# Cross-attention with a gated feed-forward: one transpose per head group, stacking copies spread out, store and weight loads reordered

## What was changed

Both parts of a pair's probabilities lie side by side and are transposed by one DMA into one tile. The twelve stacking copies of each half of the queries are issued as three fours, at three places of SyncE's program. The store of the output is issued ahead of the input's transposes, the loads of the output and feed-forward weights after the first pass's other DMAs. On TensorE the product with the values moves from the second to the fourth step of a pair, and O0 is turned first; VectorE and ScalarE follow that order.

```diff
-TURNS = ((("X0", "d"), ("O0", "c"), ("R", "d"), ("S", "d"), ("k", "a")),
+TURNS = ((("O0", "c"), ("X0", "d"), ("R", "d"), ("S", "d"), ("k", "a")),
          (("X1", "d"), ("O1", "c"), ("r", "d"), ("z", "d"), ("m", "a")))
-TURN_AT = {10: "X0", 11: "X1", 13: "O0", 14: "O1", 16: "R", 18: "r", 20: "S", 27: "z", 40: "m", 50: "k"}
+TURN_AT = {6: "O0", 9: "X0", 10: "X1", 13: "O1", 14: "R", 17: "r", 19: "S", 28: "z", 39: "m", 50: "k"}
...
-        p_h, p_l = (wkv_raw[:, n, :].bitcast(F16).rearrange("p (b t) -> p b t", b=2) for n in (2, 6))
-        pt_h, pt_l = (sb(f"pt_{p}", [P, 2, GROUP, P], F16) for p in "hl")
+        p_split = [wkv_raw[:, n, :].bitcast(F16) for n in (2, 6)]
+        p_h, p_l = ([p[:, n * HALF:(n + 1) * HALF] for p in p_split] for n in range(2))
+        pt = sb("pt", [P, 2, 2 * GROUP, P], F16)
...
-                for src, dst in ((p_h, pt_h), (p_l, pt_l)):
-                    sp.dma_start_transpose(dst[:, par, :, :], src[:, par, :]).then_inc(pt_turned[par], 16)
+                sp.dma_start_transpose(pt[:, par, :, :], p_split[par]).then_inc(pt_turned[par], 16)
 
-            def stack_queries(i, on, h):
-                sp.wait_ge(q_hi, 2 * on["a"] + h + 1)
-                sp.wait_ge(*emptied(i, f"Q{h}"))
-                    sp.wait_ge(s_ready, 8 * on["a"] - 4 + 4 * h)
-                for slot, src in enumerate((qf_h, qf_l, qf_h)):
+            def stack_queries(i, on, h, slot):
+                if slot == 0:
+                    sp.wait_ge(q_hi, 2 * on["a"] + h + 1)
+                        sp.wait_ge(s_ready, 8 * on["a"] - 4 + 4 * h)
+                if slot == 1:
+                    j = i if h == 0 else i - 1
+                    sp.wait_ge(*emptied(j, f"Q{h}"))
+                for src in ((qf_h, qf_l, qf_h)[slot],):
                     for j in range(GROUP):
                         sp.dma_start(qt[DH * slot:DH * (slot + 1), j, groups, :], src[DH * j:DH * (j + 1), groups, :]).then_inc(
                             q_stacked[h], 16)
...
                 if at(i, FIRST):
                     key_value_weights()
-                    other_weights()
...
+                if "b" in on:
+                    stack_queries(i, on, 1, 1)
                 turn_probs(on, 0)
+                if "b" in on:
+                    stack_queries(i, on, 1, 2)
                 turn_probs(on, 1)
                 turn_probs(on, 2)
                 if "a" in on:
-                    stack_queries(i, on, 0)
+                    stack_queries(i, on, 0, 0)
                 turn_probs(on, 3)
+                if "a" in on:
+                    stack_queries(i, on, 0, 1)
                 turn_probs(on, 4)
+                if "a" in on:
+                    stack_queries(i, on, 0, 2)
+                if "d" in on and not in_tail(i):
+                    store(i, on)
                 if "n" in on:
...
                     sp.dma_start_transpose(xt_h[:, :, :], xn_h).then_inc(xt_turned, 16)
                     sp.dma_start_transpose(xt_l[:, :, :], xn_l).then_inc(xt_turned, 16)
                 turn_probs(on, 5)
...
-                if "d" in on and not in_tail(i):
-                    store(i, on)
                 turn_probs(on, 6)
...
                 if "a" in on:
-                    stack_queries(i, on, 1)
+                    stack_queries(i, on, 1, 0)
                 turn_probs(on, 7)
...
+                if at(i, FIRST):
+                    other_weights()
...
                 if name in ("O0", "O1"):
-                    pe.wait_ge(o_done, 8 * on["c"] + 8)
+                    pe.wait_ge(o_done, 8 * on["c"] + (4 if name == "O0" else 8))
...
-                    if step % SLOT == 1:
+                    if step % SLOT == 3:
                         times_values(on, step // SLOT)
...
 # VectorE, a pass
                 head_max(on, 1)
                 scale_job(i, 1)
+                if c:
+                    turn_low(i, "O0", ot_h[:, 0:4, :], ot_l[:, 0:4, :])
                 head_out(i, on, 1)
+                if d:
+                    turn_low(i, "X0", x1t_h[:, 0:4, :], x1t_l[:, 0:4, :])
+                    turn_low(i, "X1", x1t_h[:, 4:8, :], x1t_l[:, 4:8, :])
                 query(i, on, 0)
...
-                if d:
-                    turn_low(i, "X0", x1t_h[:, 0:4, :], x1t_l[:, 0:4, :])
-                    turn_low(i, "X1", x1t_h[:, 4:8, :], x1t_l[:, 4:8, :])
                 head_max(on, 2)
-                query(i, on, 1)
-                if c:
-                    turn_low(i, "O0", ot_h[:, 0:4, :], ot_l[:, 0:4, :])
-                    turn_low(i, "O1", ot_h[:, 4:8, :], ot_l[:, 4:8, :])
-                head_out(i, on, 2)
                 if d:
                     route_sum(i, on)
+                if c:
+                    turn_low(i, "O1", ot_h[:, 4:8, :], ot_l[:, 4:8, :])
+                if d:
+                    route_turn(i, on)
+                query(i, on, 1)
+                head_out(i, on, 2)
...
-                if d:
-                    route_turn(i, on)
                 weight_job(i, 2)
-                head_max(on, 3)
                 if d:
                     top_k(i, on)
-                head_out(i, on, 3)
+                head_max(on, 3)
                 if d:
                     gates(i, on)
+                head_out(i, on, 3)
```

More of the change, by code:

```diff
@@ L297, in pairs_behind @@
             if g >= LATE:
-                return 32 * (4 * on["b"] + (g - LATE) // 2 + 1)
-            return 32 * (4 * on["c"] + (8 + g - LATE) // 2 + 1)
+                return 16 * (4 * on["b"] + (g - LATE) // 2 + 1)
+            return 16 * (4 * on["c"] + (8 + g - LATE) // 2 + 1)
         def positive(value):
@@ L393, in turn_probs @@
                     sp.sem_inc(sync_at, 1)
-                for src, dst in ((p_h, pt_h), (p_l, pt_l)):
-                    sp.dma_start_transpose(dst[:, par, :, :], src[:, par, :]).then_inc(pt_turned[par], 16)
-            def stack_queries(i, on, h):
-                sp.wait_ge(q_hi, 2 * on["a"] + h + 1)
-                sp.sem_inc(sync_at, 1)
-                sp.wait_ge(*emptied(i, f"Q{h}"))
-                sp.sem_inc(sync_at, 1)
-                if not isinstance(i, int) or i > 0:
-                    sp.wait_ge(s_ready, 8 * on["a"] - 4 + 4 * h)
-                sp.sem_inc(sync_at, 1)
-                groups = slice(4 * h, 4 * h + 4)
-                for slot, src in enumerate((qf_h, qf_l, qf_h)):
+                sp.dma_start_transpose(pt[:, par, :, :], p_split[par]).then_inc(pt_turned[par], 16)
+            def stack_queries(i, on, h, slot):
+                groups = slice(4 * h, 4 * h + 4)
+                if slot == 0:
+                    sp.wait_ge(q_hi, 2 * on["a"] + h + 1)
+                    sp.sem_inc(sync_at, 1)
+                    if not isinstance(i, int) or i > 0:
+                        sp.wait_ge(s_ready, 8 * on["a"] - 4 + 4 * h)
+                    sp.sem_inc(sync_at, 1)
+                if slot == 1:
+                    j = i if h == 0 else i - 1
+                    sp.wait_ge(*emptied(j, f"Q{h}"))
+                    sp.sem_inc(sync_at, 1)
+                for src in ((qf_h, qf_l, qf_h)[slot],):
                     for j in range(GROUP):
@@ L442, in iteration @@
                     sp.dma_start_transpose(xt_l[:, :, :], xn_l).then_inc(xt_turned, 16)
+                more = "n" in on and (not isinstance(i, int) or i + 2 < TILES)
                 turn_probs(on, 5)
-                if "n" in on:
-                    if not isinstance(i, int) or i + 2 < TILES:
-                        sp.dma_start(x_in[:, :], x[i + 2]).then_inc(x_loaded, 16)
-                if "d" in on and not in_tail(i):
-                    store(i, on)
+                if more:
+                    sp.dma_start(x_in[:, :], x[i + 2]).then_inc(x_loaded, 16)
                 turn_probs(on, 6)
-                more = "n" in on and (not isinstance(i, int) or i + 2 < TILES)
                 if more:
@@ L611, in times_values @@
                     dst = pv_heads[par][:, j, :]
-                    pe.matmul(dst[:, 0:DH + 1], pt_h[:, par, j, :], v_parts[:, head, 0:DH + 1], start=True, stop=False)
-                    pe.matmul(dst[:, 0:DH], pt_h[:, par, j, :], v_parts[:, head, DH + 1:2 * DH + 1], start=False, stop=False)
-                    m = pe.matmul(dst[:, 0:DH + 1], pt_l[:, par, j, :], v_parts[:, head, 0:DH + 1], start=False, stop=True)
+                    pe.matmul(dst[:, 0:DH + 1], pt[:, par, j, :], v_parts[:, head, 0:DH + 1], start=True, stop=False)
+                    pe.matmul(dst[:, 0:DH], pt[:, par, j, :], v_parts[:, head, DH + 1:2 * DH + 1], start=False, stop=False)
+                    m = pe.matmul(dst[:, 0:DH + 1], pt[:, par, GROUP + j, :], v_parts[:, head, 0:DH + 1], start=False, stop=True)
                 m.then_inc(pv_ready, 1)
@@ L626, in tail_iteration @@
                     if g == 0:
-                        turn_step(i, on, "X0")
-                        turn_step(i, on, "X1")
+                        for name in ("O0", "X0", "X1"):
```

(32 more changed lines are left out.)

## What the kernel has to compute

```python
def layer(x, ctx):
    x = x + attention(layernorm(x), ctx, ctx)      # 32 query heads, 8 key/value heads, head size 32
    return x + ffn(layernorm(x))
def attention(query, key, value):
    Q, K, V = query @ Wq + bq, key @ Wk + bk, value @ Wv + bv
    w = softmax(Q K^T / sqrt(32))                  # per head; four query heads share a key/value head
    return (w V) @ Wo + bo
def ffn(x):
    scores = (x @ Wq_w.T) @ keys.T                 # 64 experts
    gate = softmax over the top 16 of the scores, 0 elsewhere
    z = (x @ A_w.T) * gate (each gate over 8 columns)
    return 2.0 * z @ B_w.T
```

## Where the time went without the edit

| what | value |
|---|---|
| median of 3 runs | 2028.62 us (2026.28 to 2030.16) |
| profiled execution, its own time | 2028.38 us |
| profiled execution, span | 2026.6 us |
| mean granted TensorE clock | 0.921 |
| busy: PE, DVE, ACT, POOL | 1571.0, 1141.2, 850.5, 598.0 us |
| chain that ended last, by engine | PE 26%, DVE 18%, SyncE's queue 16%, issue 16%, ACT 10% |

### One profiled run, no edit

How to read it: one execution, slowest core, us unless ns; L and a number is a source line. 1 busy time by engine, 2 the same in 40 slices (tenths; PEclk the granted TensorE clock), 3 DMA queues, 4 the chain that set the end, 5 groups by cost and what they waited for, 6 DMA issues and landing times.

```text
span 2026.6 us, 45016 instructions
## 1 busy us (share of the span) xinstructions
PE 1571.0 (78%) x15872; PEld 1099.4 (54%) x15872; DVE 1141.2 (56%) x2517; ACT 850.5 (42%) x1768; POOL 598.0 (30%) x548
## 2 busy tenths in 40 slices
PE   0644787977888888787888877888888788888877
PEld 0533555655555555565555655656565565555543
DVE  4554456556555565655566565555655655556453
ACT  3245544444444444444444444444444444444340
POOL 2123432332233332322332332233233223333220
PEclk9867899999999999999999999989999998999989
DMA  9231343333344433334443333344333334443330
GB/s 361 53 85 43 82 104 92 96 89 77 98 100 101 104 87 91 80 91 101 101 101 93 98 79 84 100 100 103 100 90 90 80 93 100 100 104 69 73 74 32
DMA packets 403972, 192.49 MB, mean 95 GB/s; under 512 B 360891, under 2 KB 385595, under 8 KB 402268
## 3 DMA queue, kind: packets, MB, share of 16 engines
q1 hardware_dynamic: 403932, 191.97, 37.6%
HBM read 66.01 MB, written 16.78 MB: 41 GB/s over the span
## 4 chain that ended last, share of the span: by engine, by line
PE 26%; DVE 18%; SPq 16%; issue 16%; ACT 10%; POOL 8%; DMA 5%; DVEq 0%; POOLq 0%; ACTq 0%
PE lin L504 10%; SPq L408 9%; PE lin L489 8%; SPq L395 5%; ACT wkv_raw L1122 5%; DMA pt_l<-wkv_raw 4%; PE turn L471 4%; POOL wkv_raw L1300 4%; DVE score_max L770 3%; POOL ctx_l L1342 3%; DVE exp_bias L775 3%; DVE stats L742 2%; DVE gate L907 2%; ACT wkv_raw L1110 1%; DVE b_space L915 1%
## 5 line engine op out<-in xcount | busy, mean ns | idle before, releaser
L1122 ACT ACTIVATE wkv_raw<-scores,exp_bias,exp_scale 128x128 f32<-128x128 f32 x1024 | 385.9, 460 | 679.9 <-DVE exp_bias L775 679.7
L1300 POOL TENSOR_TENSOR wkv_raw<-wkv_raw 128x512 f16<-128x512 f32 x256 | 297.1, 1161 | 813.3 <-ACT wkv_raw L1110 806.1
L504 PE MATMUL lin<-xt_h,wq_space 128*128 128x128 f16 x4096 | 427.5, 233 | 0.0
L504 PE MATMUL lin<-xt_l,wq_space 128*128 128x128 f16 x2048 | 406.2, 233 | 0.0
L489 PE MATMUL lin<-wo_space,wkv_raw 128*128 128x512 f16 x1536 | 361.2, 382 | 27.5 <-DVE wo_space L869 26.5
L504 PEld LDWEIGHTS lin<-xt_h,wq_space 128*128 128x128 f16 x4096 | 345.9, 105 | 1.9
L612 PE MATMUL pv<-v_parts,pt_h 128*128 128x33 f16 x1024 | 106.9, 181 | 206.1 <-DMA pt_l<-wkv_raw 206.0
L770 DVE TENSOR_REDUCE score_max<-scores 128x4 f32<-128x512 f32 x256 | 175.1, 684 | 136.1 <-PE scores L596 136.1
L489 PEld LDWEIGHTS lin<-wo_space,wkv_raw 128*128 128x128 f16 x1536 | 140.8, 98 | 185.5 <-DVE wo_space L869 36.0
L504 PEld LDWEIGHTS lin<-xt_l,wq_space 128*128 128x128 f16 x2048 | 215.9, 105 | 0.0
L612 PEld LDWEIGHTS pv<-v_parts,pt_h 128*128 128x128 f16 x1024 | 86.9, 97 | 233.8 <-issue 164.9
(11 more groups left out here) (132 smaller groups left out, 2593.6 us busy)
## 6 DMA issues: line engine op xcount, KB each, us to landing
x_in<-x SPq DMA_DIRECT2D x32, 512.0 KB, 3.9
ctx_raw<-ctx_t SPq DMA_DIRECT2D x32, 512.0 KB, 3.6
qt<-qf_h SPq DMA_DIRECT2D x512, 32.0 KB, 1.9
wq_space<-x SPq DMA_DIRECT2D x31, 512.0 KB, 3.5
out<-wo_space SPq DMA_DIRECT2D x31, 512.0 KB, 4.2
qt<-qf_l SPq DMA_DIRECT2D x256, 32.0 KB, 1.9
wq_space<-wq SPq DMA_DIRECT2D x4, 1024.0 KB, 10.5
wo_space<-wo SPq DMA_DIRECT2D x4, 1024.0 KB, 22.6
```

What stands on the lines that cost most here:

```text
L504: m = pe.matmul(dst, w[:, KT * h + n, e * P:(e + 1) * P], t[:, n, :], start=False, stop=(n == KT - 1 and p == 2))
L1122: e = act.activation(probs[:, g % 2, head], scores[g % 2][:, head], ACT.Exp, bias=exp_bias[:, g % 2, j:j + 1], scale=exp_scale[:, 0:1])
L1300: pool.tensor_tensor(p_l[:, par, :], probs[:, par, :], p_h[:, par, :], ALU.subtract).then_inc(p_lo, 1)
```

## A guess before measuring

TensorE and its waits bound the kernel: 5.75 + 2.0 + 0.8 - 2 = 6.5 us a pass, plus perhaps 1 us of clock; about 29 passes give 190 to 220 us, hence 1815 us (range 1765 to 1880).

## Measured

Run time went down by 12.7%.

The changed kernel takes 1764.83 us (median of 4 runs, 1762.77 to 1786.71) against 2028.64 us before; over all executions the ratio is 0.8727, with a 95% interval of 0.8669 to 0.8786 (the two medians alone give 0.870). So it is 12.7% faster. The forecast of 1815 us was on the right side and 50 us too high; the median lies 0.2 us under the range's low end of 1765 us. The profiled execution is the slowest of the four, 1786.71 us with a span of 1784.9 us, so what its trace adds up to is some 20 us short of the median's gain.

A forecast was written before the change was run, and what follows sets the result against it.

The forecast's parts named there:

- TensorE's own waits: Steady loop: TensorE, busy 48.5 of 59 us a pass, sets the pace together with its own 10.5 us of waits.
- a better clock: Steady loop: perhaps 1 us a pass gained from a better clock than 0.93.
- the largest term: TensorE's product for pair 7: its 5.75 us wait should vanish, with the transpose 5 us earlier behind four copies.
- The store: SyncE's queue: the store moves ahead of pair 5, shrinking VectorE's 4.9 us wait and helping pair 7's chain; no separate gain.
- The other side: SyncE held by the store until the second residual ends; late input transposes cost TensorE 8 us a pass; 2070 us, chance 0.05.
- The new order: TensorE, O0 turned first: router product's 2.0 us wait goes, gated block's 1.7 us may halve; X0 costs 1 us.
- the later product: TensorE: the product that waits for pair 7 sits two steps, 1.3 us, later.
- The hidden waits: Steady loop: 1 us a pass set against the gain for waits that were hidden.
- The start: Before the steady passes: bound by weight splitting, left unchanged.
- The single transpose: SyncE's queue: one transpose at 1.23 us replaces two of 1.2 us, so another 1.2 us goes.

## Afterwards

### Why the prediction was right in its direction and its size, and wrong in its reason

The prediction held that TensorE's own waits, 10.5 of 59 us a pass, set the time, that they would shrink by 6.5 us, and that a better clock would add 1 us. They shrank from 10.4 to 3.9 us, 29 passes became 7.7 us shorter each (58.6 to 50.8), and the granted clock of one pass went from 0.93 to 1.00. That part was right, and it carries the number. The reason for the largest term was not, so that the waits fell by just what was forecast is in part luck: the edit that was given the credit did nothing when tried alone, and others in the same change did its work. Nor is the clock's part separated: the pass less its waits fell from 48.2 to 46.9 us, but with the copies spread alone the clock was 0.99 from 600 to 1200 us (0.94 before) and the pass less its waits still 47.8. The 50 us by which the forecast was too high are 23.4 us at the start less 6.2 us at the end, some 11 us in the 29 passes, and 22 us by which the profiled execution is slower than the median.

**The main cause** of the 264 us is two edits together: the new order of turns and products on TensorE, VectorE and ScalarE, and the earlier place of the output store. The new order alone, put into the kernel before, took 1883.1 us against 2028 (145 us less). The changed kernel with the old order took 1931.8 us, so SyncE's edits alone gave 96 us, 21 us of them at the start; the sum, 241 us, is close to the whole. Of SyncE's edits it is the store that counts: with only the store put back, the changed kernel took 1891.9 us, 127 us more, and was then no better than the new order without any of SyncE's edits. The kernel before with these two edits and nothing else was not run.

**The step that failed** is the first and largest term: that the 5.75 us wait for pair 7 came from twelve stacking copies ahead of its transpose in SyncE's queue, and that leaving only four ahead would remove it. Spreading the copies alone gave 2027.5 us (ratio 1.0003, interval 0.9991 to 1.0015). The largest wait named the transpose, and the queue did show the copies in front of it: pair 7's low part was ready at 1047.73 us, its transposes were issued from 1052.41 us. But that wait was one of several in a ring. VectorE's first add of the output projection waits for the store to land; pair 7's maximum, exponentials and low part come behind that add; GpSimd computes the scale of the next tile behind pair 7's low part; and VectorE's second norm and the drains of the first turns, on which TensorE waits, come behind that scale. In the kernel before, VectorE's add, pair 7's maximum, the next tile's bias and the second norm, then pair 7's low part and the scale on GpSimd:

```profile
1042.55 0.75 DVE L859 SCALAR_TENSOR_TENSOR wo_space<-lin,wo_scale,wq_space 128x512 f32<-128x512 f32 x1 [4.70 <-DMA out<-wo_space]
1043.21 0.68 DVE L770 TENSOR_REDUCE score_max<-scores 128x4 f32<-128x512 f32 x1
...
1048.11 0.23 DVE L775 TENSOR_SCALAR exp_bias<-score_max,exp_scale 128x4 f32<-128x4 f32 x1 [2.22 <-POOL exp_scale L1288]
...
1051.15 1.55 DVE L753 TENSOR_SCALAR xn<-wo_space,mean_var,rstd 128x1024 f32<-128x1024 f32 x1 [0.30 <-POOL rstd L1274]
```

```profile
1046.57 1.16 POOL L1300 TENSOR_TENSOR wkv_raw<-wkv_raw 128x512 f16<-128x512 f32 x1 [5.64 <-ACT wkv_raw L1110]
...
1047.83 0.19 POOL L1288 TENSOR_TENSOR exp_scale<-kv_undo,exp_const 128x1 f32<-128x1 f32 x1
```

The moved copies went ahead of the store, which was issued 7.2 instead of 4.6 us after its data was ready, VectorE's wait for it grew from 4.9 to 7.5 us, and TensorE's waits summed to 10.6 instead of 10.4 us: pair 7's fell to 2.1 us, and O0's turn (2.2 us), pair 5's product (1.2 us) and the first step (0.5 us) took the rest. The other way round, the new order alone removed pair 7's wait with all twelve copies in place, because TensorE came to that product later, after 3.0 us of waiting at X0's turn, and the changed kernel with the copies together again lost only 35 us (1799.8 us).

**The store** was in the prediction as a helper of the same chain, without a price. It is worth 127 us in the changed kernel; in the traces a pass takes 54.6 us with the store put back and 50.8 without. The next writer of the store's buffer is VectorE's add, in the middle of the ring, and it has to wait until the store has landed: 5.63 us in one pass with the store put back. Issued at once, the store lands before TensorE has the next product ready: the add then waits for TensorE alone. The Trainium skill, DMA: Bandwidth & Descriptors, section Anatomy of one DMA — SWDGE (gpsimd) path, says that a semaphore wait happens on the issuing sequencer before dispatch and not in the DMA engines. The trace agrees: in the changed kernel SyncE's queue itself stands ahead of the store until the second residual ends, 14.9 us in 18 passes, and the input's transposes are issued behind it. With the store put back its data was ready at 1021.97 us and it was issued at 1026.65 us, after the input's transposes, pair 5's and the next input's load.

**The other side**, that the store would hold SyncE and make the input's transposes late enough to cost TensorE 8 us a pass, did not come about: the hold is 0.8 us a pass, and TensorE has no wait for the input's transposes between 600 and 1500 us.

**The new order** was counted as 2.0 us for the router product and 0.8 us for the gated block, less 1 us for X0. These were nearly right one by one: the router's wait is gone, the gated block's fell by 0.45 instead of 0.8 us, X0's new wait is 0.67 us. What was missing is that the old order would raise a new wait as soon as another fell: with SyncE's edits and the old order, O0's turn waited 2.1 us for the bank that X0 leaves, since X0's drain on VectorE stood behind the queries and pair 1's softmax. And the later product was counted as 1.3 us for pair 7 only; with the product alone put back the kernel took 1838.2 us (73 us more), with pair 5 waiting 1.2 us and X0 1.4 us. In both of these kernels a third thing is mixed in, which no term of the prediction held: VectorE's bias of pair 1, ahead of the drains, was slowed from 0.23 to between 1.41 and 2.12 us in every pass looked at (below).

**The hidden waits** were set at 1 us a pass. The bank of the output projection's first step went from 0.95 to 1.94 us: as large as set, though the prediction did not name the wait.

**The start** was said to stay unchanged, bound by the splitting of weights. It is 23.4 us shorter. Before, TensorE's first projection began at 46.98 us, waiting for the transposed input, which SyncE had queued behind 8 MB of weights that the first pass does not use; after, at 29.36 us, waiting for the split of the queries' weights. With the weight loads put early again it began at 46.91 us and the fourth pass 14.4 us later.

**The single transpose** was counted as 1.2 us. It was not tried by itself. In the trace one transpose of 1.25 us stands where two of 1.2 us stood, and no wait of TensorE for probabilities is left to be shortened by it.

### What to carry to other kernels

The largest wait in a trace is not yet a cause: where engines form a ring over a loop, removing one wait can feed the next, and a part tried alone tells more than the largest wait does. Look for the transfer that releases a buffer to the engine in the middle of the ring; on an in-order queue, issue it as soon as its data is ready, ahead of transfers that have slack. And drain what the bottleneck engine needs next before work that only feeds later steps, the loads of the first pass included.

### What the runs showed of the hardware

Passes of the changed kernel come in two lengths, about 50.0 and 52.5 us; the profiled execution has nine of 29 above 52 us. These are, in a long pass and in the short one behind it, VectorE's bias of pair 1 (128x4 values) and GpSimd's add of the output bias to the residual, whose load has just landed:

```profile
1032.82 1.41 DVE L785 TENSOR_SCALAR exp_bias<-score_max,exp_scale 128x4 f32<-128x4 f32 x1
...
1083.78 0.23 DVE L785 TENSOR_SCALAR exp_bias<-score_max,exp_scale 128x4 f32<-128x4 f32 x1
```

```profile
1031.76 2.44 POOL L1332 TENSOR_TENSOR wq_space<-wq_space,bo_all 128x1024 f32<-128x1024 f32 x1 [0.32 <-DMA wq_space<-x]
...
1084.28 2.36 POOL L1332 TENSOR_TENSOR wq_space<-wq_space,bo_all 128x1024 f32<-128x1024 f32 x1 [1.87 <-DMA wq_space<-x]
```

When GpSimd's add was already under way, the tiny instruction took 1.41 us instead of 0.23 and ended at 1034.23 us, with the add (1034.20); when it started 0.5 us ahead of the add it was not touched. Behind it in the long pass stands the drain of O0, and X0 waited 1.49 us, against 0.32 us in the short one. The Trainium skill, SBUF — State Buffer, section SBUF: two separate sides, calls the port pair that VectorE and GpSimd share an exclusive lock: of a GpSimd instruction and a VectorE instruction that needs the pair (in a two-port mode, or with two inputs in SBUF), the one that starts first holds it to its end, and the other is blocked. These rows agree with it.

The trace has the same pattern throughout. Of the 26 passes that start from 266 to 1536 us, eight take more than 52 us, and in just these the bias took 1.41 to 1.89 us and X0 waited 1.49 to 1.98 us; in the other eighteen they are 0.23 and 0.32 us. In the changed kernel with the product with the values put back to the second step of a pair, all 16 passes from 636 to 1426 us are of the slowed kind (the bias 1.41 to 2.06 us), and all but one of them take 52.3 to 52.7 us. So here an earlier landing of the load, relative to VectorE's work, goes with a longer pass, by the instruction it lets start. No kernel was run in which only the start of that add was moved, so what the collision costs by itself is not shown; X0's 1.2 us more are about half of the 2.5 us.
